# Expert weights split in three pieces at other places, the head reordered, the second pair's copies moved: an attention and expert layer on eight cores

## The chip, the cores and the metric

The kernel runs on all 8 cores of one Trainium2 chip. Each core does the same program on 4 of the 32 samples; nothing is exchanged between the cores. The metric is device time in microseconds (us) of the slowest core. Engines are called TensorE (PE in the profile, its weight loads PEld), VectorE (DVE), ScalarE (ACT), GpSimd (POOL) and SyncE (SP, which here only issues transfers).

## What is computed

```python
def reference(x, ...):                       # x: 32 x 375 x 64
    h = _L0_tok_ref(x, score_proj)           # keep the 187 tokens of highest score, each times sigmoid(score)
    h = h + _L0_attn_ref(_layernorm(h), ...) # 8 heads of width 8, q and k normalised, times a scale,
                                             # plus a relative bias by distance, softmax, values, projection
    h = h + _L0_ffn_ref(_layernorm(h), ...)  # router picks 2 of 8 experts; each expert is 64 -> 128 gelu -> 64
    return h
```

All eight experts are computed for every token, and the router's weights (zero for six of the eight) are applied afterwards. To keep float32 precision with f16 matmuls, an operand is split into a high f16 part and a low f16 part, the difference: the queries, the keys, the expert weights `w1`, the router's weights `wr` and the second bias `b2` are all treated so.

## The kernel before

The work of a core is a list of short steps, written out by hand once for each engine; each engine runs its list strictly in order and waits on semaphores. The order of the calls in the code is therefore the schedule, and an engine that waits at one step holds all that stands behind it.

**Head (0 to about 33 us).** Scores, ranks and one-hot matrices are made for samples b = 0 to 3, then `gather(b)` (L1213, 12 matmuls) collects the kept tokens on TensorE, and ACT copies them out (`gathered_tokens`, L425). The samples are then worked in two groups of two, called pairs here: pair 0 is b = 0 and 1, pair 1 (the second) is b = 2 and 3. For a pair: `moments` (DVE L757, L760), `ln_roots` (ACT L432, L434), `normalise` (DVE L807), `transpose_tokens` (TensorE L1224), queries, keys and values (L1236), and their lengths. For each b: `scale_heads` (DVE L834), `high_parts` and `repeated_parts` (ACT L479, L486), `low_parts` (DVE L844 for b = 0, POOL L351 for the others), `transpose_heads` (TensorE L1255), and the copies out of the accumulators: `queries_turned` (ACT L492), `keys_turned` (ACT L500, two quarters of the keys) and `transposed_keys` (DVE L857, the other two).

**Attention (about 28 to 82 us).** For each b there are eight steps `row_max(b, n)` on TensorE (L1275 and L1277, the logits in one orientation), and for each of them `split_max(b, n)` on DVE (L864), which takes the row maximum. Two accumulators alternate, so `row_max(b, n)` waits for `split_max(b, n - 2)`. After four maxima `queries_less_max(b, g)` transposes the queries with the maximum taken in (TensorE L1285), ACT copies them (L505), and `logits(b, u)` (L1301, L1305) follows, eight for a b, with `exps(b, u)` on ACT (L512). `weigh(b, u)` (L1321) multiplies by the values. The results of a b go through `outputs_back` (L1330), `divide` (DVE L872, L874), `normed_outputs` (L1337), `normed_out` (ACT L526) and `project` (L1344), and DVE adds them (`add_attention`, L881).

**Expert weights.** SP loads them after the bias tables. ACT's `high_weights` (L562: w1s L565, wrs L566, b2hi L567) waits for all three loads and stands behind `exps(2, 4)`. DVE's `low_weights` (L996, L997) and `bias_rows` (L1003, L1005) wait for all three of them and stand between `split_max(3, 1)` and `split_max(3, 2)`. The first reader is `route(0)` on TensorE (L1361), at 79 us.

**Experts (80 us to the end).** Layer 1 (`first`, L1370), gelu on ACT (L559), layer 2 (`second`, L1391, L1393), then the weighting and sums on DVE and POOL.

`keep_awake(n)` (L1404) are n matmuls whose result nobody reads; they fill TensorE's idle places in the head.

Of the kernel before, what the change touches and what calls it, by code (L numbers as in the profile page):

```python
# [88 lines left out]
def audio_tower(nc, x, small, weights, row_params, experts, w1_twice, w2_rows, b2_twice, rel_log, out):  # L89
# [7 lines left out]
    with ctx:  # L97
# [6 lines left out]
        def sem(name):  # L104
# [137 lines left out]
            c_small c_weights c_rows m2b_scaled t1_act kT_zero low0_done sooner_done spare""".split()  # L242
# [11 lines left out]
         sooner_done, spare) = [S[n] for n in names]  # L254
# [125 lines left out]
        def _(act):  # L380
# [181 lines left out]
            def high_weights():  # L562

                act.wait_ge(c_moe, 16 * 3)
                nc.scalar.activation(w1s[:, :, 0, :], w1raw[:, :, :], ACT.Copy, scale=WSCALE)  # L565
                nc.scalar.activation(wrs[:, 0, :], wr_raw, ACT.Copy, scale=WSCALE)  # L566
                nc.scalar.activation(b2hi[:, :], b2raw[:, :], ACT.Copy).then_inc(experts_ready, 1)  # L567
# [24 lines left out]
            gathered_tokens(3)  # L592
            queries_turned(0)
            keys_turned(0)
            ln_roots(1)
            high_parts(1)
            repeated_parts(1)

# [5 lines left out]
            normed_tokens(1)  # L604
            exps(0, 2)
            queries_less_max(0, 1)
            exps(0, 3)
# [12 lines left out]
            exps(1, 1)  # L620
            high_parts(2)
            repeated_parts(2)
            exps(1, 2)
            attention_out(0)
            queries_less_max(1, 1)
            exps(1, 3)
            queries_turned(2)
            keys_turned(2)
# [18 lines left out]
            high_weights()  # L647
# [38 lines left out]
        def _(dve):  # L686
# [306 lines left out]
            def low_weights():  # L993

                dve.wait_ge(experts_ready, 1)
                nc.vector.scalar_tensor_tensor(w1s[:, :, 1, :], w1raw[:, :, :], WSCALE, w1s[:, :, 0, :], ALU.mult, ALU.subtract)  # L996
                nc.vector.scalar_tensor_tensor(wrs[:, 1, :], wr_raw, WSCALE, wrs[:, 0, :], ALU.mult,  # L997
                                               ALU.subtract).then_inc(experts_ready, 1)

            def bias_rows():  # L1000

                dve.wait_ge(experts_ready, 2)
                nc.vector.tensor_scalar(b2raw[:, :], b2raw[:, :], ident[0:2, 1:2], None, ALU.mult).then_inc(experts_ready, 1)  # L1003
                dve.wait_ge(experts_ready, 3)
                nc.vector.scalar_tensor_tensor(b2rows[0:2, :], b2hi[:, :], part_sign[:, :], b2raw[:, :], ALU.mult,  # L1005
                                               ALU.add).then_inc(experts_ready, 1)
# [50 lines left out]
            rank_column(3, 2)  # L1057
            for n in range(2, 2 + NEWTON):
                len_step(0, n)
            scale_heads(0)  # L1060
            place_column(3, 0)
            low_parts(0)
            place_column(3, 1)
            place_column(3, 2)
            scale_heads(1)
            moments(2)
# [589 lines left out]
```

## Time and profile before

| | us |
|---|---|
| median of 3 runs | 110.07 |
| their range | 109.85 to 113.12 |
| time of the profiled execution | 109.89 |
| span on its slowest core, core 6 | 108.2 |
| spans of the eight cores | 106.2 to 108.2 |
| busy on core 6: TensorE, DVE, ACT, POOL | 94.0, 77.5, 58.9, 20.9 |

The profiled execution's own time, 109.89, is the span of its slowest core, 108.2, and 1.7 around it. The profile is of core 6. Busy time of TensorE includes the fillers, and the ends of matmuls are modelled: a matmul's duration covers its passage through the array, and the next one starts before it ends. A bracket behind a row of the timeline is the engine's idle time just before it, and the work that ended it. PEclk is the clock granted to TensorE, as a share of the full 2.4 GHz; its other level, 0.50, is 1.2 GHz.

### The profile page before, as it was taken

Reading aid. Unit: us, or ns where it says so; the run is one execution under the profiler, and the core shown is the slowest. Engines: PE = TensorE matmul, PEld = TensorE weight load, DVE = VectorE, ACT = ScalarE, POOL = GpSimd, SP = SyncE. Lnnn points to the kernel's source line nnn. Section 1 sums busy time; section 2 is a strip of 40 time slices with the busy share of each in tenths; the row PEclk is TensorE's granted clock in tenths of the full one; section 3 lists DMA queues with packets and bytes.
Section 4 is the critical chain, followed back from the end, with each engine's and each line's share of the span. In section 5 each row is a group of like instructions: output and inputs, shape, how many; then the busy total and the mean of one; then the engine's idle time right before and its main releaser. Section 6 shows DMA issues by size and latency. Waiting matters only on the chain.

```text
span 108.2 us, 2549 instructions; the slowest of 8 cores (106.2 to 108.2 us)
## 1 busy us (share of the span) xinstructions
PE 94.0 (87%) x913; PEld 70.5 (65%) x913; DVE 77.5 (72%) x265; ACT 58.9 (54%) x157; POOL 20.9 (19%) x57
## 2 busy tenths in 40 slices
PE   1999998997989999968999943999798999999960
PEld 1765896996778766545855822645575688798750
DVE  5769969998898537654472567547776789999382
ACT  3982712543826766575876571125569765647130
POOL 7560300010040000030400000000000006678810
PEclk9999999999999999999999996569999999999996
DMA  2610340694000000000000000000000000000000
GB/s 45 108 51 2 88 85 0 169 279 174 0 3 0 0 6 0 0 3 0 0 6 0 0 0 0 6 0 0 0 0 6 0 3 0 9 15 16 17 13 14
DMA packets 4514, 3.02 MB, mean 28 GB/s; under 512 B 1251, under 2 KB 4243, under 8 KB 4501
## 3 DMA queue, kind: packets, MB, share of 16 engines
q1 hardware_dynamic: 4351, 2.81, 10.4%
q10 hardware_dynamic: 150, 0.04, 0.5%
q8 instruction: 7, 0.11, 0.5%
q14 instruction: 6, 0.05, 0.2%
HBM read 2.65 MB, written 0.21 MB: 26 GB/s over the span
## 4 chain that ended last, share of the span: by engine, by line
PE 60%; DVE 23%; ACT 7%; issue 5%; POOL 2%; ACTq 0%; POOLq 0%; DVEq 0%
PE s L1301 8%; PE s L1404 7%; PE s L1393 6%; PE s L1275 5%; PE s L1305 4%; PE s L1277 4%; DVE stack L864 4%; PE MB L1321 3%; PE s L1370 2%; PE s L1421 2%; PE s L1236 2%; PE s L1196 2%; DVE yw L981 2%; DVE n_z L911 2%; PE s L1285 1%
## 5 line engine op out<-in xcount | busy, mean ns | idle before, releaser
L864 DVE TENSOR_REDUCE stack<-s 94x2 f16<-94x374 f32 x32 | 17.0, 546 | 13.0 <-PE s L1277 12.8
L512 ACT ACTIVATE P<-s 94x376 f32<-94x376 f32 (+1 forms) x32 | 15.2, 478 | 15.9 <-PE s L1305 12.6
L1301 PE MATMUL s<-bias_k,flip 96*94 96x376 f16 (+1 forms) x64 | 16.7, 344 | 0.0
L372 POOL TENSOR_TENSOR yw<-yw 94x256 f32<-94x256 f32 (+2 forms) x18 | 9.1, 505 | 38.9 <-DVE yw L981 37.9
L1404 PE MATMUL s<-ident 128*128 128x128 f16 (+1 forms) x178 | 14.2, 236 | 2.3 <-POOL ident L318 2.3
L1404 PEld LDWEIGHTS s<-ident 128*128 128x128 f16 (+1 forms) x178 | 12.5, 109 | 3.5 <-POOL ident L318 2.3
L559 ACT ACTIVATE hT<-s,experts_p 128x188 f32<-128x188 f32 x32 | 11.2, 421 | 3.5 <-PE s L1370 3.4
L1275 PE MATMUL s<-bias_q,flip 96*94 96x374 f16 x32 | 11.3, 352 | 1.3 <-ACT qT L492 0.6
L1277 PE MATMUL s<-kT,qT 128*94 128x374 f16 x32 | 10.9, 341 | 0.0
L1305 PE MATMUL s<-qT,kT 128*94 128x188 f16 (+1 forms) x64 | 10.9, 252 | 0.0
L1305 PEld LDWEIGHTS s<-qT,kT 128*94 128x94 f16 (+1 forms) x64 | 8.3, 129 | 2.9
L1393 PE MATMUL s<-w,hT 128*94 128x64 f32 x96 | 10.0, 249 | 0.0
L1393 PEld LDWEIGHTS s<-w,hT 128*94 128x94 f32 x96 | 8.8, 162 | 1.4 <-issue 1.1
L1301 PEld LDWEIGHTS s<-bias_k,flip 96*94 96x94 f16 (+1 forms) x64 | 7.1, 132 | 2.5 <-issue 0.6
L1321 PE MATMUL MB<-P,V 93*32 93x188 f32 (+1 forms) x128 | 8.3, 345 | 0.0
L1370 PE MATMUL s<-xsT,w1s 128*128 128x188 f16 x64 | 7.8, 245 | 0.3 <-ACT hT L559 0.3
L351 POOL TENSOR_TENSOR stack<-qn,stack 94x128 f16<-94x128 f32 x6 | 2.4, 424 | 27.4 <-ACT stack L479 27.4
L1275 PEld LDWEIGHTS s<-bias_q,flip 96*94 96x94 f16 x32 | 4.1, 127 | 4.3 <-issue 1.6
L1370 PEld LDWEIGHTS s<-xsT,w1s 128*128 128x128 f16 x64 | 5.1, 101 | 1.4 <-ACT hT L559 0.7
L743 DVE SCALAR_TENSOR_TENSOR flags<-s,sc,before 125x375 f16<-125x375 f32 x9 | 5.2, 605 | 0.4 <-PE s L1196 0.3
L505 ACT ACTIVATE qT<-s 128x188 f16<-128x188 f16 x8 | 2.6, 322 | 5.1 <-PE s L1285 5.0
L1285 PE MATMUL s<-ident,stack 94*128 94x94 f16 x16 | 2.1, 222 | 3.3 <-DVE stack L864 3.2
(189 smaller groups left out, 173.0 us busy)
## 6 DMA issues: line engine op xcount, KB each, us to landing
bias_k<-bias_scratch SPq DMA_DIRECT2D x2, 423.0 KB, 6.7
w1raw<-w_twice_dram SPq DMA_DIRECT2D x1, 512.0 KB
bias_q<-bias_scratch SPq DMA_DIRECT2D x1, 421.5 KB, 4.8
X<-in_x_dram SPq DMA_DIRECT2D x4, 90.0 KB, 3.6
w<-w_rows_dram SPq DMA_DIRECT2D x1, 256.0 KB, 6.2
out_dram<-yo SPq DMA_DIRECT2D x4, 23.5 KB
out_dram<-yo SPq DMA_DIRECT2D x4, 23.2 KB
w_all<-weights_dram SPq DMA_DIRECT2D x1, 65.0 KB
```

The costliest lines, as they stand in the source:

```text
L372: nc.gpsimd.tensor_tensor(yw[:, m, 0:half, :], yw[:, m, 0:half, :], yw[:, m, half:2 * half, :], ALU.add).then_inc(y_sum, 1)
L512: nc.scalar.activation(P[0:rows, pair, 2 * k:2 * k + 2, :].rearrange("p j l -> p (j l)"), s2[0:rows, 512 * k:512 * k + 2 * LQ], ACT.Exp, s ...
L559: nc.scalar.activation(hT[:, e, 2 * b:2 * b + 2, :].rearrange("p t l -> p (t l)"), layer1[n % 4][:, 0:LQ], ACT.Gelu, bias=b1c[:, e:e + 1], ...
L864: nc.vector.tensor_reduce(stack[:, b, half, 0, 2 * j:2 * j + 2, 24:25], s1[0:HALF, 512 * (n % 2):512 * (n % 2) + 2 * NSEL].rearrange("p (h ...
L1275: mm(o.rearrange("p (h m) -> p h m", h=2), flip16[:, :], bias_q[:, 2 * j:2 * j + 2, shear:shear + NSEL], start=True, stop=False)
L1277: mm(o.rearrange("p (h m) -> p h m", h=2), qT1[:, b, g, half * HALF:(half + 1) * HALF], kT[:, b, g, hh:hh + 2, 0:NSEL], start=False, stop= ...
L1301: mm(s2[0:rows, at:at + 2 * LQ].rearrange("p (h l) -> p h l", h=2), flip16[:, 0:rows], bias_k[:, part, h0:h0 + 2, shear:shear + LQ], start ...
L1305: last = mm(s2[0:rows, at + j * LQ:at + (j + 1) * LQ], kT[:, b, g, 2 * k + j, tile * HALF:tile * HALF + rows], qT2[:, g, :], start=False, ...
L1321: last = mm(MB[QW * hh:QW * hh + QW, g * LQ:(g + 1) * LQ], V[0:rows, b, tile, 4 * g + hh, :], P[0:rows, u, hh, :], start=tile == 0, stop=t ...
L1370: last = mm(layer1[n % 4][:, 0:LQ], w1s[:, e, part, :], xsT[:, 2 * b:2 * b + 2, :].rearrange("p t l -> p (t l)"), start=part == 0, stop=pa ...
L1393: last = mm(o[:, (e - at) * C:(e - at + 1) * C], hT[:, e, m, :], w2[:, e, :], start=False, stop=True, skip_group_check=True)
L1404: mm(bank[:, 0:128], operand[:, :], operand[:, :], start=True, stop=True)
```

## The change

- ACT's conversion of the weights is cut in two: w1 and wr (`high_weights`) go to the head, behind `ln_roots(1)` and ahead of `queries_less_max(0, 0)`; b2 (`high_biases`) goes behind `exps(1, 3)`.
- DVE's `low_weights` is cut in two halves of four experts, ahead of and behind `split_max(1, 2)`; `bias_rows` goes behind `split_max(2, 7)`. New semaphores stand for the one that counted all of them.
- In the head `gather(3)` moves on TensorE from ahead of `transpose_heads(0)` to between `row_max(0, 0)` and `row_max(0, 1)`; ten fillers fewer stand there. On DVE `rank_column(3, 2)`, `low_parts(0)`, `transposed_keys(0)`, the moments and the first maxima change places; on ACT `gathered_tokens(3)` and `ln_roots(1)` move back. `transpose_tokens(1)` moves behind `queries_less_max(0, 1)`.
- For b = 2, ACT makes `high_parts` and `repeated_parts` ahead of `exps(1, 1)`, and `queries_turned` and `keys_turned` ahead of `exps(1, 3)`.

The diff, without the lists of semaphore names:

```diff
--- before.py
+++ after.py
...
@@ -563,8 +564,11 @@
 
                 act.wait_ge(c_moe, 16 * 3)
                 nc.scalar.activation(w1s[:, :, 0, :], w1raw[:, :, :], ACT.Copy, scale=WSCALE)
-                nc.scalar.activation(wrs[:, 0, :], wr_raw, ACT.Copy, scale=WSCALE)
-                nc.scalar.activation(b2hi[:, :], b2raw[:, :], ACT.Copy).then_inc(experts_ready, 1)
+                nc.scalar.activation(wrs[:, 0, :], wr_raw, ACT.Copy, scale=WSCALE).then_inc(experts_ready, 1)
+
+            def high_biases():
+
+                nc.scalar.activation(b2hi[:, :], b2raw[:, :], ACT.Copy).then_inc(b2_done, 1)
 
             empty_values()
             hidden_bias(1)
@@ -589,21 +593,22 @@
             gathered_tokens(2)
             high_parts(0)
             repeated_parts(0)
-            gathered_tokens(3)
             queries_turned(0)
             keys_turned(0)
-            ln_roots(1)
+            gathered_tokens(3)
             high_parts(1)
             repeated_parts(1)
+            ln_roots(1)
+            high_weights()
 
             queries_less_max(0, 0)
             queries_turned(1)
             exps(0, 0)
             keys_turned(1)
             exps(0, 1)
-            normed_tokens(1)
             exps(0, 2)
             queries_less_max(0, 1)
+            normed_tokens(1)
             exps(0, 3)
             exps(0, 4)
             squares(2)
@@ -617,15 +622,16 @@
             exps(0, 7)
 
             exps(1, 0)
-            exps(1, 1)
             high_parts(2)
             repeated_parts(2)
+            exps(1, 1)
             exps(1, 2)
             attention_out(0)
+            queries_turned(2)
             queries_less_max(1, 1)
+            keys_turned(2)
             exps(1, 3)
-            queries_turned(2)
-            keys_turned(2)
+            high_biases()
             exps(1, 4)
             normed_out(0)
             high_parts(3)
@@ -644,7 +650,6 @@
             queries_less_max(2, 1)
             exps(2, 3)
             exps(2, 4)
-            high_weights()
             normed_out(1)
             exps(2, 5)
             exps(2, 6)
@@ -990,20 +995,22 @@
                 nc.vector.tensor_reduce(yo[:, m // 2, m % 2, :].rearrange("p (d o) -> p d o", o=1),
                                         yw[:, m, :, :].rearrange("p e d -> p d e"), AX.X, ALU.add).then_inc(y_last, 1)
 
-            def low_weights():
-
-                dve.wait_ge(experts_ready, 1)
-                nc.vector.scalar_tensor_tensor(w1s[:, :, 1, :], w1raw[:, :, :], WSCALE, w1s[:, :, 0, :], ALU.mult, ALU.subtract)
-                nc.vector.scalar_tensor_tensor(wrs[:, 1, :], wr_raw, WSCALE, wrs[:, 0, :], ALU.mult,
-                                               ALU.subtract).then_inc(experts_ready, 1)
+            def low_weights(half):
+
+                if half == 0:
+                    dve.wait_ge(experts_ready, 1)
+                    nc.vector.scalar_tensor_tensor(wrs[:, 1, :], wr_raw, WSCALE, wrs[:, 0, :], ALU.mult, ALU.subtract)
+                e = slice(half * E // 2, (half + 1) * E // 2)
+                nc.vector.scalar_tensor_tensor(w1s[:, e, 1, :], w1raw[:, e, :], WSCALE, w1s[:, e, 0, :], ALU.mult,
+                                               ALU.subtract).then_inc(low_done, 1)
 
             def bias_rows():
 
-                dve.wait_ge(experts_ready, 2)
-                nc.vector.tensor_scalar(b2raw[:, :], b2raw[:, :], ident[0:2, 1:2], None, ALU.mult).then_inc(experts_ready, 1)
-                dve.wait_ge(experts_ready, 3)
+                dve.wait_ge(b2_done, 1)
+                nc.vector.tensor_scalar(b2raw[:, :], b2raw[:, :], ident[0:2, 1:2], None, ALU.mult).then_inc(b2_masked, 1)
+                dve.wait_ge(b2_masked, 1)
                 nc.vector.scalar_tensor_tensor(b2rows[0:2, :], b2hi[:, :], part_sign[:, :], b2raw[:, :], ALU.mult,
-                                               ALU.add).then_inc(experts_ready, 1)
+                                               ALU.add).then_inc(b2_masked, 1)
 
             def attention_out(b):
 
@@ -1054,29 +1061,28 @@
             len_step(0, 0)
             len_step(0, 1)
             rank_column(3, 1)
-            rank_column(3, 2)
             for n in range(2, 2 + NEWTON):
                 len_step(0, n)
             scale_heads(0)
+            rank_column(3, 2)
+            low_parts(0)
             place_column(3, 0)
-            low_parts(0)
+            for hh in range(2):
+                transposed_keys(0, hh)
             place_column(3, 1)
             place_column(3, 2)
             scale_heads(1)
+            split_max(0, 0)
             moments(2)
-            for hh in range(2):
-                transposed_keys(0, hh)
+            split_max(0, 1)
+            split_max(0, 2)
+            split_max(0, 3)
             moments(3)
             ln_step(1, 0)
-
-            split_max(0, 0)
-            split_max(0, 1)
+            split_max(0, 4)
             for n in range(1, 1 + NEWTON):
                 ln_step(1, n)
-            split_max(0, 2)
-            split_max(0, 3)
             normalise(1)
-            split_max(0, 4)
             split_max(0, 5)
             transposed_keys(1, 0)
             transposed_keys(1, 1)
@@ -1085,7 +1091,9 @@
 
             split_max(1, 0)
             split_max(1, 1)
+            low_weights(0)
             split_max(1, 2)
+            low_weights(1)
             len_step(1, 0)
             len_step(1, 1)
             split_max(1, 3)
@@ -1112,12 +1120,11 @@
                 transposed_keys(3, hh)
             split_max(2, 6)
             split_max(2, 7)
+            bias_rows()
 
             split_max(3, 0)
             divide(1)
             split_max(3, 1)
-            low_weights()
-            bias_rows()
             split_max(3, 2)
             split_max(3, 3)
             add_attention(1)
@@ -1439,18 +1446,16 @@
             queries_keys_values(1)
             keep_awake(4)
             gather(2)
-            keep_awake(46)
-            gather(3)
-            keep_awake(2)
+            keep_awake(44)
             transpose_heads(0)
             keep_awake(12)
 
             pe.wait_ge(const_pool, 10)
             pe.wait_ge(q_loaded, 16)
             row_max(0, 0)
+            gather(3)
+            row_max(0, 1)
             keep_awake(4)
-            row_max(0, 1)
-            keep_awake(6)
             row_max(0, 2)
             keep_awake(6)
             row_max(0, 3)
@@ -1464,11 +1469,11 @@
             keep_awake(6, bank=MB)
             logits(0, 0)
             row_max(0, 6)
-            transpose_tokens(1)
             logits(0, 1)
             row_max(0, 7)
             logits(0, 2)
             queries_less_max(0, 1)
+            transpose_tokens(1)
             logits(0, 3)
 
             row_max(1, 0)
@@ -1566,7 +1571,9 @@
 
 
             pe.wait_ge(c_moe2, 16)
-            pe.wait_ge(experts_ready, 4)
+            pe.wait_ge(experts_ready, 1)
+            pe.wait_ge(low_done, 2)
+            pe.wait_ge(b2_masked, 2)
             pe.wait_ge(t1_out, 2 * B)
             pe.wait_ge(t1_act, 2 * B)
             pe.wait_ge(neg_max, 8 * B)
```

## Rows read from the trace of the kernel before

**Rows 1.** Spans of the cores: span and mean granted TensorE clock.

```profile
core 0: 106.5 us, clock 0.971
core 6: 108.2 us, clock 0.961
```

**Rows 2.** Timeline, TensorE, core 6, 62 to 78 us: start, duration, line, operation, idle before.

```profile
63.43 0.55 PE L1344 MATMUL MB<-w_all,onT 65*94 65x64 f32 x4 [0.61 <-ACT onT L526]
66.76 0.34 PE L1285 MATMUL s<-ident,stack 94*128 94x94 f16 x2 [2.79 <-DVE stack L864]
72.99 0.36 PE L1275 MATMUL s<-bias_q,flip 96*94 96x374 f16 x1
77.53 0.32 PE L1337 MATMUL MB<-ident,on 94*64 94x94 f32 x2 [0.76 <-DVE on L874]
```

**Rows 3.** Timeline, ACT, core 6, 61 to 63 us.

```profile
61.51 1.04 ACT L565 ACTIVATE w1s<-w1raw 128x1024 f16<-128x1024 f32 x1
62.56 0.61 ACT L567 ACTIVATE b2hi<-b2raw 2x512 f16<-2x512 f32 x1
```

**Rows 4.** Timeline, DVE, core 6, 63 to 67 us.

```profile
63.20 1.23 DVE L996 SCALAR_TENSOR_TENSOR w1s<-w1raw,w1s 128x1024 f16<-128x1024 f32 x1 [1.58 <-ACT b2hi L567]
65.72 0.99 DVE L864 TENSOR_REDUCE stack<-s 94x2 f16<-94x374 f32 x2
```

**Rows 5.** Busy time by stretch, core 6: us, PE, PEld, DVE, ACT, POOL, PEclk, DMA share, GB/s.

```profile
65.50:66.00 0.50, 0.00 (x0) 0.00 (x0) 0.50 (x2) 0.00 (x0) 0.00 (x0) 0.51 0.00 0
```

**Rows 6.** Timeline, TensorE, core 0, 66 to 72 us.

```profile
66.10 0.26 PE L1285 MATMUL s<-ident,stack 94*128 94x94 f16 x2 [2.79 <-DVE stack L864]
71.35 0.36 PE L1275 MATMUL s<-bias_q,flip 96*94 96x374 f16 x1
```

**Rows 7.** Timeline, ACT, core 6, the key copies of b = 2.

```profile
48.69 0.98 ACT L500 ACTIVATE kT<-MA 32x376 f16<-32x376 f16 x2
```

**Rows 8.** Timeline, TensorE, core 6, the first two row maxima of b = 2.

```profile
48.72 0.36 PE L1275 MATMUL s<-bias_q,flip 96*94 96x374 f16 x1 [0.56 <-ACT qT L492]
49.72 0.36 PE L1275 MATMUL s<-bias_q,flip 96*94 96x374 f16 x1 [0.48 <-ACT kT L500]
```

**Rows 9.** Timeline, DVE, core 6, two idle places, at 37.8 and at 57.9 us.

```profile
38.54 0.55 DVE L864 TENSOR_REDUCE stack<-s 94x2 f16<-94x374 f32 x1 [0.78 <-PE s L1277]
59.83 0.55 DVE L864 TENSOR_REDUCE stack<-s 94x2 f16<-94x374 f32 x1 [1.98 <-PE s L1277]
```

**Rows 10.** Timeline, TensorE, core 6, 25 to 33 us.

```profile
25.75 1.17 PE L1213 MATMUL MB<-X,onehot 125*94 125x64 f32 x10 [0.53 <-DVE onehot L750]
26.87 0.33 PE L1255 MATMUL s<-ident,stack 94*128 94x94 f16 x4
28.27 0.33 PE L1275 MATMUL s<-bias_q,flip 96*94 96x374 f16 x1 [0.23 <-DVE kT L857]
29.68 0.36 PE L1275 MATMUL s<-bias_q,flip 96*94 96x374 f16 x1
32.91 0.48 PE L1301 MATMUL s<-bias_k,flip 96*94 96x376 f16 x2
```

**Rows 11.** Timeline, DVE, core 6, 22 to 32 us.

```profile
22.73 0.60 DVE L743 SCALAR_TENSOR_TENSOR flags<-MB,sc,before 125x375 f16<-125x375 f32 x1
24.92 0.49 DVE L844 TENSOR_TENSOR stack<-qn,stack 94x128 f16<-94x128 f32 x2 [0.19 <-ACT stack L479]
28.16 0.35 DVE L757 BATCH_NORM_STATS2 stats<-hsel 94x6 f32<-94x64 f32 x2
30.78 1.00 DVE L864 TENSOR_REDUCE stack<-s 94x2 f16<-94x374 f32 x2
```

**Rows 12.** Timeline, ACT, core 6, 29 to 33 us.

```profile
29.25 0.20 ACT L434 ACTIVATE ln_y<-ln_y 94x4 f32<-94x4 f32 x1
32.13 0.33 ACT L505 ACTIVATE qT<-s 128x188 f16<-128x188 f16 x1 [1.97 <-PE s L1285]
```

**Rows 13.** Busy time by stretch, core 6, after the loads; columns as in rows 5.

```profile
27.00:28.00 1.00, 1.00 (x21) 0.87 (x18) 0.56 (x2) 0.80 (x3) 0.00 (x0) 1.00 0.00 0
```

More of the change, by code:

```diff
@@ L241, in audio_tower @@
             gelu_done y_ready y_read y_sum y_out h_copied y_last out_done half_ready half_weighed
-            c_small c_weights c_rows m2b_scaled t1_act kT_zero low0_done sooner_done spare""".split()
+            c_small c_weights c_rows m2b_scaled t1_act kT_zero low0_done sooner_done low_done
+            b2_done b2_masked spare""".split()
         S = {n: sem(n) for n in names}
@@ L253, in audio_tower @@
          half_ready, half_weighed, c_small, c_weights, c_rows, m2b_scaled, t1_act, kT_zero, low0_done,
-         sooner_done, spare) = [S[n] for n in names]
+         sooner_done, low_done, b2_done, b2_masked, spare) = [S[n] for n in names]
         gates = (gates0, gates1, gates2)
```

## The prediction

> **What bounds the kernel now.** I read the spans of the cores first, then the chain of waits, then the timelines of the places where the chain leaves TensorE, and last the busy time and clock in short stretches.
>
> Most cores are like core 0, and core 6 is 1.7 us longer [rows 1]. The chain that ended last is mostly TensorE, and the page shows that engine nearly filled from 50 us to the end but for one hole. There, on core 6, TensorE waits 0.61 and then 2.79 us, the second time for a row maximum [rows 2]. The maximum is late for a reason outside attention: ACT starts the weights' high parts at 61.51 and is at b2 until 63.17 [rows 3]; DVE waits 1.58 us for the last of the three, works on the weights from 63.20, and only at 65.72 takes the two maxima that TensorE wants [rows 4]. So the chain runs ACT weights, DVE weights, maxima, `queries_less_max(3, 0)` at 66.76.
>
> The hole has a second price. TensorE's clock falls to 0.5 in its course [rows 5], and on core 6 its matmuls are at the slow pitch until about 72.5. From `queries_less_max(3, 0)` to the first matmul of `row_max(3, 7)` core 6 takes 72.99 - 66.76 = 6.23 us [rows 2], core 0, whose clock fell later in the same stretch and rose sooner, 71.35 - 66.10 = 5.25 [rows 6].
>
> The two other places where TensorE waits are small: for the copies of b = 2 at 48 to 50 us [rows 7, 8], and in the head.
>
> **Part 1: the weights leave the hole.** Without them `split_max(3, 2)` and `(3, 3)` run as soon as `row_max(3, 3)` is through, about 62.95, and `normed_out(1)` no longer stands behind `high_weights` on ACT, so `project(1)` starts at 62.65 instead of 63.43 (the wait of 0.61 goes, the issue around it too). It takes 0.31, so `queries_less_max(3, 0)` starts at 63.0 instead of 66.76: 3.76 us off. The hole is under 0.1 us then, so the clock has no reason to fall. At full clock the same matmuls to `row_max(3, 7)` are 0.09 + 0.48 (logits) + 0.65 (two maxima) + 0.58 + 0.45 + 0.36 + 0.59 + 0.45 (logits, weigh, a maximum, logits, weigh, with the gaps that the same pairs show ten us sooner), 3.65 us. Against 6.23 that gives back 2.6 on core 6, and against 5.25 it gives 1.6 on core 0. DVE keeps up: in these 3.65 us it has two maxima, 1.2 us of moments and one more maximum. What comes next is the wait of 0.76 for DVE's `divide(2)` [rows 2]. From `row_max(3, 7)` to it are 77.53 - 72.99 = 4.54 us, already at full clock, so that stretch stays as it is.
>
> **Where the weights go.** On DVE the first half stands where 0.78 us were idle and `bias_rows` where 1.98 were [rows 9]. Between 63.20 and 65.72 the whole lot took 2.52 us [rows 4]: w1 1.14 of it, wr 0.10, `bias_rows` 1.2. Half of w1 is between 0.57 (half of it) and 0.73 (the small wr operation's 0.16 on top), so the first place takes 0.67 to 0.83 against 0.78, and a maximum comes at most 0.05 late, whose accumulator is wanted 2 us later. The second half is behind `split_max(1, 2)`, where DVE waited for ACT's squares for about 1.0 us. `bias_rows` has 0.8 us to spare. Hence nothing for DVE; if the cover were gone, w1's two halves and wr would cost up to 1.56 and `bias_rows` 1.2. On ACT b2, 0.52, stands where it waited over 1 us for logits. Nothing again.
>
> The row for w1 on DVE is 1.23 us for 1024 elements in a partition [rows 4]. The Trainium skill, "VectorE: DVE Perf Modes", section on the TRN2 errata, says that an operation from SBUF pays a fixed extra per instruction and that many small tiles pay it each time, which speaks against the cut; by the formula that it gives for a float32 tensor_tensor add, (N + 151)/0.96 ns, a half takes an estimated 0.69 us and two 1.38, 0.15 more than the one. By that rule the sum would be 102.9 while idle time covers it and 103.05 if it did not.
>
> **Part 2: the copies of b = 2.** ACT's high parts go ahead of `exps(1, 1)`, so POOL is done before TensorE asks: a wait of 0.43 us before `transpose_heads(2)` goes. Then `queries_turned(2)` starts at 47.1 instead of 48.20, `queries_less_max(1, 1)` follows, and the two key copies at 47.9 instead of 48.69, 0.98 us for both [rows 7]. `row_max(2, 1)` starts at 48.9 instead of 49.72 [rows 8]: 0.8 off. Behind the copies stands `exps(1, 3)`, half a microsecond later relative to its logits, and `logits(1, 5)` asks for it only at 50.2, a microsecond after it is done. POOL's low parts of b = 3 move forward by as much and are through 0.2 before TensorE comes. From 50 to 60 us TensorE is full, so the 0.8 stays. Bounds: 0 (if POOL or ACT eats it) and 1.0 (both waits [rows 8]).
>
> **Part 3: the head.** `transpose_heads(0)` no longer stands behind `gather(3)`, 1.17 us of matmuls behind the last one-hots [rows 10]. It now waits for `low_parts(0)` on DVE. That operation was at 24.92; ahead of it goes a place column (0.37) and comes the rank column (0.60 [rows 11]), but `scale_heads(0)` itself is 0.35 sooner because the rank column no longer precedes it. I get 24.6 to 25.1 and the transposes at 25.2 instead of 26.87, and `row_max(0, 0)`, 1.40 behind [rows 10], at 26.6. Then `gather(3)` stands between: `row_max(0, 1)` at 28.0, `(0, 2)` at 28.7 and `(0, 3)` at 29.4, at the pitch of 0.70 that 28.27 and 29.68 show [rows 10]. The Newton steps no longer stand between the maxima on DVE, so the fourth ends at 29.4 + 0.5 + 0.55 = 30.45 instead of 31.78 [rows 11]: 1.3 sooner.
>
> But ACT now has `ln_roots(1)` and `high_weights` ahead of its copy `queries_less_max(0, 0)`. `moments(3)` starts at 30.37. From there to the end of the second root are 1.29 us (28.16 to 29.45 [rows 11, 12]), so ACT is free at 31.6. The two weight operations take 62.56 - 61.51 = 1.05 [rows 3], the copy 0.33 [rows 12], and `logits(0, 0)` starts at 33.0 to 33.1 instead of 32.91 [rows 10]. The earlier maxima are spent on a wait of some 1.4 us on TensorE, for ACT. Behind it `exps(0, 1)` waits too, and `transpose_tokens(1)` fills that. I take 0.13 us lost. Bounds: 1.26 gained (all of it, logits at 31.65) and 0.5 lost (ACT's copy itself comes 0.5 later, 32.62 for 32.13 [rows 12]). The loads are no obstacle: nothing moves after 27 us [rows 13].
>
> **The sum.** Against the profiled execution's own time, 109.89: -0.8 (part 2), -3.76 and -2.6 (part 1), +0.13 (head) = 102.86, say 102.9. The cores like core 0 give 1.0 us less and start 1.7 lower, so core 6 or its like still sets the end. The median of the runs before is 110.07, 0.2 above that execution; I leave it out.
>
> **Rivals.**
> - *The head's gain is kept.* If ACT gets through the roots and weights before the fourth maximum, `logits(0, 0)` comes at 31.65: 102.86 - 1.26 - 0.13 = 101.5. For it: the maxima do come sooner. Against: `moments(3)` stands behind them in DVE's list, and ACT behind that. 0.17.
> - *The clock falls in the head.* The new wait of 1.4 us, in a stretch with gathers and smaller gaps of 0.6 and 0.35 before it, may bring the clock to 0.5, as the hole of 0.61 and 2.79 did [rows 2, 5]. What follows is filled with matmuls, so it would cost as there, 1.6 to 2.6: 104.5 to 105.5. Against: waits of 0.76 left it at full. 0.16.
> - *The clock falls at b = 3 all the same*, or the slow stretch was not the clock but DVE: the 2.6 is not given back, 105.5. 0.08.
> - *No gain: the weights reach ACT too late.* ACT's wait for all three loads now stands in the head, and behind it the first copy of the queries, all logits and all exps. It is free while they land before 31.6; each microsecond later is one lost. From 36.4 on (4.8 later) the result is within 2%; landing at 41.5 gives 102.9 + 9.9 = 112.8, slower. Against: they land by 27 us here [rows 13]. 0.04.
>
> **How the numbers follow.** 0.55 for the forecast, whose own range is 102.2 to 103.6 (part 2's bounds and the DVE cover). The range of 8 in 10 reaches from the first rival to the second: 101.3 to 105.3, leaving out the last two. About 2% is what a measurement of this kernel tells from no change: faster by more 0.96, within it 0.03, slower 0.01.
>
> **What would show it.** Right: no wait over 0.3 us before `queries_less_max(3, 0)`, PEclk at full from 60 to 75 us, `row_max(2, 1)` 0.8 sooner relative to `row_max(1, 7)`, a wait of over 1 us on TensorE before `logits(0, 0)` that ends with ACT's copy. Wrong: `logits(0, 0)` before 32.3, a PEclk of 0.5 between 31 and 40, DVE's weight halves holding a maximum that TensorE waits for, or ACT waiting for a DMA in the head.

## The result

| | before | after |
|---|---|---|
| median on the same chip, us | 110.14 (109.85 to 113.12) | 102.98 (102.84 to 103.07) |
| ratio, 95% interval | | 0.936 [0.933, 0.938] |
| the profiled execution, us | 109.89 | 102.84 |
| span of its slowest core, us | 108.2 (core 6) | 101.1 (core 5) |
| busy: TensorE, DVE, ACT, POOL, us | 94.0, 77.5, 58.9, 20.9 | 90.4, 76.9, 59.0, 21.0 |

A second set of runs of the changed kernel on another occasion (e0 below) gave 102.53, ratio 0.9325 [0.9283, 0.9366]. The forecast was 102.9. In some executions, of the kernel before too, one core or two end about 3 us behind the rest and the time is as much longer, like the 113.12 above; the ratios leave such executions out, the medians do not.

The page of the changed kernel: the clock in 40 slices, and the chain that ended last by engine.

```profile
PEclk9999999999999999999999999999999999999997
...
PE 63%; DVE 21%; ACT 7%; issue 5%; POOL 1%; DVEq 0%; POOLq 0%; ACTq 0%
```

The spans of its cores; [rows 1] answers to them.

```profile
core 0: 100.1 us, clock 0.988
core 5: 101.1 us, clock 0.994
```

The clock is at full in every slice but the last, in which TensorE has nothing left to do. The chain is mostly TensorE still, and the engines do the same work as before; only TensorE's busy time has shrunk by 3.6 us, since matmuls at the slow pitch counted longer, and ten fillers are gone. (The pitch is the time from the start of one matmul to the start of the next; here the slow one goes with a clock of 0.50.) The distance between the slowest core and core 0 was 1.7 us and is 1.0. All of that 1.0 lies ahead of `len_v` (20.45 on core 0, 21.47 on core 5); before, 0.67 lay there and 1.0 came from the longer slow clock.

**Where the time went.** TensorE of core 5, at the places that the prediction named; [rows 2, 8, 10] answer to them.

```profile
32.77 0.52 PE L1308 MATMUL s<-bias_k,flip 96*94 96x376 f16 x2 [1.18 <-ACT qT L506]
...
35.23 0.26 PE L1292 MATMUL s<-ident,stack 94*128 94x94 f16 x2 [0.16 <-DVE stack L869]
...
36.46 0.33 PE L1282 MATMUL s<-bias_q,flip 96*94 96x374 f16 x1
...
49.02 0.36 PE L1282 MATMUL s<-bias_q,flip 96*94 96x374 f16 x1 [0.62 <-ACT kT L501]
...
62.27 0.26 PE L1292 MATMUL s<-ident,stack 94*128 94x94 f16 x2
...
65.92 0.36 PE L1282 MATMUL s<-bias_q,flip 96*94 96x374 f16 x1
...
70.46 0.32 PE L1344 MATMUL MB<-ident,on 94*64 94x94 f32 x2 [0.76 <-DVE on L879]
```

The same engine before, core 6, at the one place that the rows ahead of the prediction lack, `row_max(1, 0)`.

```profile
36.24 0.33 PE L1275 MATMUL s<-bias_q,flip 96*94 96x374 f16 x1
```

DVE's `len_v`, ahead of every edit that acts, is the zero for comparing cores: 21.35 us here, and 21.47 after, in the rows of DVE further down.

```profile
21.35 0.68 DVE L816 TENSOR_REDUCE len_v<-sq 94x64 f32<-94x512 f32 x1 [0.21 <-ACT sq L463]
```

| from, to | before | after | difference | forecast |
|---|---|---|---|---|
| start to `len_v` | 21.35 | 21.47 | +0.12 | 0 |
| to `row_max(1, 0)` | 14.89 | 14.99 | +0.10 | +0.13 |
| to `row_max(2, 1)` | 13.48 | 12.56 | -0.92 | -0.8 |
| to `queries_less_max(3, 0)` | 17.04 | 13.25 | -3.79 | -3.76 |
| to `row_max(3, 7)` | 6.23 | 3.65 | -2.58 | -2.6 |
| to the matmuls after `divide(2)` | 4.54 | 4.54 | 0 | 0 |
| to the end | 30.67 | 30.64 | -0.03 | 0 |
| sum | 108.2 | 101.1 | -7.10 | -7.03 |

The table is the whole result: two terms of the hole, one of the copies, nothing from the head, nothing given back behind. The bracket of 2.79 us before `queries_less_max(3, 0)` is gone, that of 0.76 before `divide(2)`'s reader stands as it was, and the two stretches behind the old hole have full clock:

```profile
60.00:65.00 5.00, 5.00 (x47) 3.87 (x45) 3.73 (x14) 2.67 (x7) 0.00 (x0) 1.00 0.02 3
65.00:70.00 5.00, 4.70 (x49) 2.62 (x47) 4.31 (x21) 2.74 (x9) 0.00 (x0) 1.00 0.00 0
```

The columns are as in [rows 5]. What [rows 2] showed as 6.23 us from `queries_less_max(3, 0)` to `row_max(3, 7)` is 3.65 at the fast pitch.

In the head TensorE waits 1.18 us at 32.77 for ACT's copy. ACT of core 5 there:

```profile
30.93 0.30 ACT L433 ACTIVATE ln_y<-mv,eps 94x4 f32<-94x4 f32 x1 [1.79 <-DVE mv L765]
...
31.37 1.04 ACT L566 ACTIVATE w1s<-w1raw 128x1024 f16<-128x1024 f32 x1
32.32 0.19 ACT L567 ACTIVATE wrs<-experts_p 128x8 f16<-128x8 f32 x1
32.41 0.30 ACT L506 ACTIVATE qT<-s 128x188 f16<-128x188 f16 x1
```

DVE of core 5: `len_v`, the head, and the places where the weights went; [rows 9, 11] answer to them.

```profile
21.47 0.68 DVE L821 TENSOR_REDUCE len_v<-sq 94x64 f32<-94x512 f32 x1 [0.21 <-ACT sq L464]
...
30.21 0.34 DVE L762 BATCH_NORM_STATS2 stats<-hsel 94x6 f32<-94x64 f32 x2
...
32.07 0.98 DVE L812 TENSOR_SCALAR xn<-hsel,mv,ln_y 94x64 f32<-94x64 f32 x4
32.97 0.54 DVE L869 TENSOR_REDUCE stack<-s 94x2 f16<-94x374 f32 x1
33.43 0.71 DVE L862 COPY kT<-MA 32x376 f16<-32x376 f16 x2
34.17 1.00 DVE L869 TENSOR_REDUCE stack<-s 94x2 f16<-94x374 f32 x2
...
37.90 0.15 DVE L1002 SCALAR_TENSOR_TENSOR wrs<-experts_p,wrs 128x8 f16<-128x8 f32 x1
37.97 0.68 DVE L1004 SCALAR_TENSOR_TENSOR w1s<-w1raw,w1s 128x512 f16<-128x512 f32 x1
38.77 0.55 DVE L869 TENSOR_REDUCE stack<-s 94x2 f16<-94x374 f32 x1
39.23 0.68 DVE L1004 SCALAR_TENSOR_TENSOR w1s<-w1raw,w1s 128x512 f16<-128x512 f32 x1
...
59.13 0.55 DVE L869 TENSOR_REDUCE stack<-s 94x2 f16<-94x374 f32 x1 [0.82 <-PE s L1284]
```

ACT goes roots, w1 (1.04), wr (0.19), the copy of the queries, as forecast. DVE's two halves take 0.68 each, the maximum between them starts at 38.77 with no wait, and `bias_rows`, now behind `split_max(2, 7)`, leaves DVE idle for 0.82 us before 59.13, where the forecast had 0.8 to spare.

### The profile page after: what moved, and what is told of

It is laid out like the page before. It is cut to its first block, busy times and chain, and to the rows that moved or that the text cites. A ratio compares the mean times of both kernels' runs of the same rounds, so it can differ in the third digit from the quotient of the medians.

```text
span 101.1 us, 2531 instructions; the slowest of 8 cores (100.0 to 101.1 us)
## 1 busy us (share of the span) xinstructions
PE 90.4 (89%) x903; PEld 68.7 (68%) x903; DVE 76.9 (76%) x266; ACT 59.0 (58%) x157; POOL 21.0 (21%) x57
## 4 chain that ended last, share of the span: by engine, by line
PE 63%; DVE 21%; ACT 7%; issue 5%; POOL 1%; DVEq 0%; POOLq 0%; ACTq 0%
PE s L1308 8%; PE s L1411 7%; PE s L1400 6%; PE s L1282 5%; PE s L1284 4%; PE s L1312 4%; PE MB L1328 4%; PE s L1428 2%; PE s L1377 2%; PE s L1243 2%; DVE stack L869 2%; PE s L1203 2%; DVE yw L986 2%; DVE n_z L916 2%; PE MB L1400 1%
## 5 line engine op out<-in xcount | busy, mean ns | idle before, releaser
L1308 PE MATMUL s<-bias_k,flip 96*94 96x376 f16 (+1 forms) x64 | 15.7, 325 | 1.2 <-ACT qT L506 1.2
L1411 PE MATMUL s<-ident 128*128 128x128 f16 (+1 forms) x168 | 13.3, 237 | 2.3 <-POOL ident L319 2.3
L1411 PEld LDWEIGHTS s<-ident 128*128 128x128 f16 (+1 forms) x168 | 11.8, 110 | 3.3 <-POOL ident L319 2.3
L1282 PE MATMUL s<-bias_q,flip 96*94 96x374 f16 x32 | 10.6, 332 | 0.9 <-ACT kT L501 0.6
L1312 PE MATMUL s<-qT,kT 128*94 128x188 f16 (+1 forms) x64 | 10.4, 243 | 0.0
L1284 PE MATMUL s<-kT,qT 128*94 128x374 f16 x32 | 10.3, 323 | 0.0
L1312 PEld LDWEIGHTS s<-qT,kT 128*94 128x94 f16 (+1 forms) x64 | 7.8, 122 | 2.4
L986 DVE TENSOR_TENSOR yw<-s,wfull 94x512 f32<-94x512 f32 (+1 forms) x6 | 3.8, 638 | 1.4 <-PE s L1400 1.4
L1328 PEld LDWEIGHTS MB<-P,V 93*32 93x32 f32 (+1 forms) x128 | 2.7, 108 | 2.6 <-issue 1.0
```

What stands on the lines that cost most here:

```text
L1282: mm(o.rearrange("p (h m) -> p h m", h=2), flip16[:, :], bias_q[:, 2 * j:2 * j + 2, shear:shear + NSEL], start=True, stop=False)
L1284: mm(o.rearrange("p (h m) -> p h m", h=2), qT1[:, b, g, half * HALF:(half + 1) * HALF], kT[:, b, g, hh:hh + 2, 0:NSEL], start=False, stop= ...
L1308: mm(s2[0:rows, at:at + 2 * LQ].rearrange("p (h l) -> p h l", h=2), flip16[:, 0:rows], bias_k[:, part, h0:h0 + 2, shear:shear + LQ], start ...
L1312: last = mm(s2[0:rows, at + j * LQ:at + (j + 1) * LQ], kT[:, b, g, 2 * k + j, tile * HALF:tile * HALF + rows], qT2[:, g, :], start=False, ...
L1328: last = mm(MB[QW * hh:QW * hh + QW, g * LQ:(g + 1) * LQ], V[0:rows, b, tile, 4 * g + hh, :], P[0:rows, u, hh, :], start=tile == 0, stop=t ...
L1411: mm(bank[:, 0:128], operand[:, :], operand[:, :], start=True, stop=True)
```

## The experiments

All times are medians, and the kernel before ran beside each on the same chip (110.17 to 110.28). The theory to test was the prediction's (T1), against rivals for each term. In the diffs the lists are the order of the calls on one engine.

**e1, the weights alone.** The kernel before with the three pieces of the weights moved; head and copies as before.

```diff
 # ACT
 repeated_parts(1)
+high_weights()
 queries_less_max(0, 0)
...
 keys_turned(2)
+high_biases()
...
 exps(2, 4)
-high_weights()
 # DVE
 split_max(1, 1)
+low_weights(0)
 split_max(1, 2)
+low_weights(1)
...
 split_max(2, 7)
+bias_rows()
...
 split_max(3, 1)
-low_weights()
-bias_rows()
```

> The kernel before with only the weights' three pieces moved; head and copies of b = 2 in their old order. Theory (the hole and its slow clock are the whole of the large gain, and the weights fit into idle time of ACT and DVE): 109.9 - 3.8 - 2.6 = 103.5 us, TensorE at full clock from 60 to 75 us, and no cost in the head, where ACT was idle for 1.97 us before queries_less_max(0, 0). Rival A (the three parts only work together, since the weights need the room that the new head makes): 104.5 us or more, with a wait for ACT's copy before logits(0, 0). Rival B (the copies of b = 2 add nothing): 102.9.

Measured: 103.83, ratio 0.941 [0.933, 0.950]. No core shows a low clock behind the head. TensorE, core 3, the slowest:

```profile
63.24 0.26 PE L1293 MATMUL s<-ident,stack 94*128 94x94 f16 x2
```

No bracket: no wait. `queries_less_max(3, 0)` is 41.63 us behind `len_v`, before 45.41. So the moved weights alone bring 6.4 of the 7.2 us, and they fit the old head too: on core 0 `logits(0, 0)` starts at 32.20, before at 32.24.

**e2, the head alone.** The weights stay in the hole, with wr ahead of w1 on DVE and w1 there in two operations, as in the changed kernel's code; so too in e3 and e10. The head is that of the change on all three engines, less `high_weights`; the core of it:

```diff
 # TensorE
-keep_awake(46)
-gather(3)
-keep_awake(2)
+keep_awake(44)
 transpose_heads(0)
...
 row_max(0, 0)
-keep_awake(4)
+gather(3)
 row_max(0, 1)
 # DVE
 scale_heads(1)
+split_max(0, 0)
 moments(2)
...
+split_max(0, 1)
+split_max(0, 2)
+split_max(0, 3)
 moments(3)
 ...
```

> The kernel before with only the head's new order; all weight work stays behind exps(2, 4) and split_max(3, 1), the low half still in two pieces. Theory (the new order makes the maxima sooner and only the weights on ACT take it away again): logits(0, 0) at about 31.7 on a core where it was at 32.9, but row_max(0, 7) still waits for the maximum behind normalise(1), so 0.5 to 0.9 us of it stays: 109.1 us. Rival (the order itself gains nothing): 110.0.

Measured: 112.20 (111.71 to 115.09), ratio 1.018 [1.009, 1.027]: no gain, rather a loss. TensorE of core 0, where `logits(0, 0)` starts at 30.93, 1.3 us sooner than before:

```profile
30.93 0.52 PE L1308 MATMUL s<-bias_k,flip 96*94 96x376 f16 x2
...
32.77 0.36 PE L1282 MATMUL s<-bias_q,flip 96*94 96x374 f16 x1 [0.35 <-DVE stack L869]
...
34.43 0.26 PE L1292 MATMUL s<-ident,stack 94*128 94x94 f16 x2 [0.65 <-DVE stack L869]
```

The lead is gone by 34.43: TensorE now waits 0.35 and 0.65 us for row maxima, and `row_max(1, 0)` starts 14.98 us behind `len_v`, before 14.89. So the reordered head gains nothing even where ACT has no weights to convert. What made it slower lies behind the hole, as in e3: on core 5 `queries_less_max(3, 0)` still comes 0.46 us sooner behind `len_v` than before, and the span is 110.0 against 108.2 of core 6 before.

**e3, the copies of b = 2 alone.**

```diff
 # ACT
 exps(1, 0)
-exps(1, 1)
 high_parts(2)
 repeated_parts(2)
+exps(1, 1)
 exps(1, 2)
 attention_out(0)
-queries_less_max(1, 1)
-exps(1, 3)
 queries_turned(2)
+queries_less_max(1, 1)
 keys_turned(2)
+exps(1, 3)
```

> The kernel before with only the copies of b = 2 sooner. Theory: row_max(2, 1) 0.9 us sooner behind row_max(1, 7) and all of it kept to the end: 109.0 us. Rival (the 0.9 is lost in the hole at 63 us, which waits for the weights): it is not, since the weights stand behind exps(2, 4) and come sooner too; if it were, 109.9.

Measured: 110.49 (110.34 to 110.60), the same as before (110.28), where 109.0 was expected. The spans and clocks of its cores:

```profile
core 0: 103.5 us, clock 0.986
core 5: 108.6 us, clock 0.936
```

`row_max(2, 1)` comes 27.46 to 27.47 us behind `len_v` on every core, before 28.37: the 0.9 is there. The hole is shorter too, since DVE's w1 no longer waits for b2; core 5:

```profile
64.63 0.34 PE L1293 MATMUL s<-ident,stack 94*128 94x94 f16 x2 [2.22 <-DVE stack L869]
```

That is 43.94 us behind `len_v` for 45.41, so 1.5 us are won ahead of this row, and core 0 keeps them to its end. But behind the hole the clock is low for 0 us on core 0, 3.4 on core 1, 6.8 on 3 and 4, and 13.7 on 2, 5, 6 and 7; in the profiled execution before it was 3.4 on six cores and 6.8 on two. One stretch of core 5, columns as in [rows 5]:

```profile
70.00:75.00 5.00, 5.00 (x36) 1.90 (x35) 2.94 (x14) 1.34 (x5) 0.00 (x0) 0.50 0.00 0
```

TensorE is filled there, and its clock is still 0.50. In e2 the same: 3.4 us on core 0 (span 106.0), 6.8 on five cores, 13.7 on cores 5 and 7 (110.0). So while the hole stands, the slowest core's clock decides, and a microsecond won ahead of the hole can be swallowed. What makes the slow stretch longer isn't shown: e2 and e3 share the new order of DVE's weights and with it the hole of 2.22 us, and no run has that order alone with the hole open.

**e4, fillers in the hole.** The kernel before, with matmuls that nobody reads at the place of the wait.

```diff
 # TensorE
 project(1)
+keep_awake(45)
 queries_less_max(3, 0)
```

> The kernel before, with 45 matmuls that nobody reads put ahead of queries_less_max(3, 0), where TensorE waited 2.79 us for the weights. The weights stay where they were. Theory (the clock's fall has a price of its own, 2.6 us on core 6): the hole stays 3.8 us long but the clock stays at 1.00, so 109.9 - 2.6 = 107.3 us. Rival (the slow stretch behind the hole is DVE's or ACT's): 109.9, or more by the fillers.

Measured: 107.57, ratio 0.975 [0.968, 0.982]. TensorE of core 7, the slowest:

```profile
64.08 2.68 PE L1404 MATMUL s<-ident 128*128 128x128 f16 x45
...
67.02 0.26 PE L1285 MATMUL s<-ident,stack 94*128 94x94 f16 x2 [0.27 <-DVE stack L864]
```

The 2.68 us of fillers stand where the idle time was, `queries_less_max(3, 0)` comes no sooner (45.41 us behind `len_v`, as in [rows 2]), and the clock is at full on all cores. From there to `row_max(3, 7)` are 3.66 us instead of 6.23. That alone takes 2.7 us off the median: the clock's price, apart from the wait's, and the 2.6 of the sum.

**e10, the copies with the fillers.** e3 with the hole filled.

```diff
 # TensorE, on top of e3
 project(1)
+keep_awake(36)
 queries_less_max(3, 0)
```

> The run with the copies alone, which came out at 110.5 and had cores whose clock stayed low for 3.4, 6.8 or 13.7 us behind the hole, with 36 matmuls that nobody reads put into the hole. Theory (the copies give 0.9 us on every core and the clock took it back on the slowest): no core's clock falls, and against the kernel before with fillers, 107.57, it is 0.9 us less for the copies and 0.57 less for the sooner start of DVE's half: 106.1 us. Rival (the 0.9 is lost somewhere else): 107.0 or more.

Measured: 106.40 (106.09 to 106.55), ratio 0.966 [0.963, 0.969], spans 103.3 to 104.2, no low clock. TensorE, core 2, the slowest:

```profile
65.37 0.26 PE L1293 MATMUL s<-ident,stack 94*128 94x94 f16 x2 [0.20 <-DVE stack L869]
```

Against e4, which ran on another occasion, the median is 1.17 less. The traces are more exact: this row is 43.91 us behind `len_v`, in e4 45.41, 1.50 less, of which 0.57 is the hole (2.22 us without fillers instead of 2.79) and 0.93 the copies. They do gain once the clock cannot take it back.

**e0, the changed kernel again**, beside e5, e6 and e7.

> The changed kernel itself, once more, as the neighbour of the next three on the same chip: 103.0 us.

Measured: 102.53 (102.25 to 102.96). Two sets of this kernel, on two occasions, differ by 0.45, so smaller differences between kernels are read from the traces.

**e5, the weights ahead of the roots on ACT.**

```diff
 # ACT
 repeated_parts(1)
-ln_roots(1)
 high_weights()
+ln_roots(1)
 queries_less_max(0, 0)
```

> The changed kernel with one line moved: high_weights ahead of ln_roots(1) on ACT, where ACT waits 1.79 us for the moments. Theory T1, the prediction's (the head's gain is spent on ACT's wait for the roots and the weights, so it comes back once the weights are out of that chain): the wait of 1.18 us before logits(0, 0) goes and the time falls by about 1 us, to 102.0. Theory T2, from the run with the head alone (ACT and DVE bind alike: behind normalise(1) and transposed_keys(1), split_max(0, 5) and (0, 7) are as late as before): logits(0, 0) 1.1 us sooner, but waits of 0.35 and 0.65 us for maxima appear behind it, and the time stays at 103.0.

Measured: 102.85, ratio 0.935 [0.932, 0.938]. TensorE of core 4:

```profile
31.77 0.52 PE L1308 MATMUL s<-bias_k,flip 96*94 96x376 f16 x2
...
33.62 0.36 PE L1282 MATMUL s<-bias_q,flip 96*94 96x374 f16 x1 [0.35 <-DVE stack L869]
...
35.28 0.26 PE L1292 MATMUL s<-ident,stack 94*128 94x94 f16 x2 [0.66 <-DVE stack L869]
...
36.50 0.33 PE L1282 MATMUL s<-bias_q,flip 96*94 96x374 f16 x1
```

`logits(0, 0)` starts at 31.77 with no wait, 1.0 us sooner than at 32.77 in the changed kernel, and all of it goes in waits for maxima, the same pair as in e2; `row_max(1, 0)` is at 36.50, after at 36.46. This refutes what the prediction said of the head: ACT's wait is not by itself what spends the earlier maxima, since they are spent without it too.

**e6, the maxima first on DVE too.**

```diff
 # DVE, on top of e5
 split_max(0, 4)
+split_max(0, 5)
 for n in range(1, 1 + NEWTON):
     ln_step(1, n)
 normalise(1)
-split_max(0, 5)
-transposed_keys(1, 0)
-transposed_keys(1, 1)
 split_max(0, 6)
 split_max(0, 7)
+transposed_keys(1, 0)
+transposed_keys(1, 1)
```

> As the last one, and on DVE split_max(0, 5) goes ahead of the Newton steps and normalise(1), and transposed_keys(1) behind split_max(0, 7). T2: both waits for maxima shrink, row_max(1, 0) comes 0.7 to 1.0 us sooner than in the changed kernel, and all of it is kept: 102.1 us. T1: no more than the last run gave. If something else binds the stretch (exps(0, 1) behind keys_turned(1) on ACT), half of it: 102.5.

Measured: 101.91 (101.68 to 101.97), ratio 0.926 [0.923, 0.929], and in a second set, e6_again, 102.04 (101.74 to 102.18), ratio 0.927 [0.924, 0.929].

> The kernel of e6_maxima_first once more, as the neighbour of the next ones on the same chip: 101.9 us.

TensorE of core 2:

```profile
31.61 0.52 PE L1308 MATMUL s<-bias_k,flip 96*94 96x376 f16 x2
...
34.32 0.26 PE L1292 MATMUL s<-ident,stack 94*128 94x94 f16 x2 [0.41 <-DVE stack L869]
...
35.55 0.33 PE L1282 MATMUL s<-bias_q,flip 96*94 96x374 f16 x1
```

DVE of the same core, with the maxima in pairs ahead of the keys' copies (34.18):

```profile
33.27 1.00 DVE L869 TENSOR_REDUCE stack<-s 94x2 f16<-94x374 f32 x2
34.18 0.71 DVE L862 COPY kT<-MA 32x376 f16<-32x376 f16 x2
```

The pair of waits is one of 0.41 now, `row_max(1, 0)` comes at 35.55 for 36.46, and `row_max(2, 1)` 26.76 us behind `len_v`, after 27.55: 0.8 of the head's 1.3. This version beats both kernels: the changed one beside it (e0) by 0.6 us, and in the second set e8, which is as fast as the changed one, by 0.8. ACT's order alone had brought nothing (e5); DVE's alone wasn't tried.

**e9, the tokens last.** On top of e5 an attempt on the rest of the 1.3.

```diff
 # DVE
 split_max(0, 4)
+split_max(0, 5)
 for n in range(1, 1 + NEWTON):
     ln_step(1, n)
-normalise(1)
-split_max(0, 5)
-transposed_keys(1, 0)
-transposed_keys(1, 1)
 split_max(0, 6)
 split_max(0, 7)
+transposed_keys(1, 0)
+transposed_keys(1, 1)
+normalise(1)
 # TensorE
 queries_less_max(0, 1)
-transpose_tokens(1)
...
 logits(0, 4)
-queries_keys_values(2)
+transpose_tokens(1)
 row_max(1, 2)
+queries_keys_values(2)
 # ACT
-normed_tokens(1)
 exps(0, 3)
 exps(0, 4)
+normed_tokens(1)
```

> As e6_maxima_first, and further: on DVE the Newton steps stay, then split_max(0, 6) and (0, 7), the key copies, and normalise(1) last; transpose_tokens(1) goes behind logits(0, 4), and queries_keys_values(2) behind row_max(1, 2). If DVE is what still holds the stretch (0.41 us before queries_less_max(0, 1) in e6), TensorE comes to logits(0, 5) another 0.5 to 0.8 us sooner: 101.3 us. Rival (ACT's exps(0, 1), behind keys_turned(1), takes the place): 101.9, with a wait for ACT before logits(0, 3). Second rival (the tokens come so late that the queries of b = 2 and with them transpose_heads(2) wait): 102.3 or more.

Measured: 105.29, of 105.37, 105.26, 105.32 and one of 102.39: a miss. The order gains nothing: on core 0 of the profiled one `row_max(2, 1)` comes 26.99 us behind `len_v`, 0.23 later than in e6, and the execution without a late core, 102.39, is 0.35 above e6_again. The wait for a maximum before `queries_less_max(0, 1)` is down to 0.16 us, but a new one stands before the queries, keys and values, for the tokens that ACT now copies later:

```profile
36.61 0.86 PE L1243 MATMUL MA<-w_all,xnT 65*94 65x192 f32 x4 [0.38 <-ACT xnT L457]
```

And in the three longer executions one or two cores are 3 us behind the rest, 103.6 against 99.7 to 100.6 in the profiled one. What made them late lies ahead of every edit: `len_v` is at 24.51 on core 1 and 20.77 on core 0. TensorE of core 1, one of the two:

```profile
13.54 3.19 PE L1411 MATMUL s<-ident 128*128 128x128 f16 x28
```

The same fillers on core 0:

```profile
11.22 1.73 PE L1411 MATMUL s<-ident 128*128 128x128 f16 x28
```

Core 1's busy time and clock in the same place, columns as in [rows 5]:

```profile
14.00:16.00 2.00, 2.00 (x22) 2.00 (x21) 1.16 (x6) 0.16 (x2) 0.00 (x0) 1.00 0.28 72
```

28 matmuls take 3.19 us on core 1 and 1.73 on core 0, at a PEclk of 1.00 in the row. Why the start was at the slow pitch for longer in three of the four executions of this kernel stays open. Its order need not have a part in it: a core as late as that stands also in one execution each of e1 (105.0 against at most 101.5), of e4 (108.8 against 105.7) and of the kernel before beside e0 (111.4 against 108.4). None of these was profiled, so whether they were late for the same reason isn't known.

**e7, the wait of the head doubled.** The changed kernel with a second conversion of w1 on ACT, into a tensor that nobody reads.

```diff
 nc.scalar.activation(w1s[:, :, 0, :], w1raw[:, :, :], ACT.Copy, scale=WSCALE)
+nc.scalar.activation(w1x[:, :, :], w1raw[:, :, :], ACT.Copy, scale=WSCALE)
```

> The changed kernel with ACT's conversion of w1 done a second time, into a tensor that nobody reads. Output as the reference's. Theory (in the changed kernel ACT's path to queries_less_max(0, 0) sets the head, DVE's has 0.2 us of slack at most): the second conversion's 0.95 us is all on the path, 103.9 us, and the wait before logits(0, 0) grows from 1.18 to 2.1 us. It also tells whether a single wait of 2.1 us lowers the clock: if it does on some cores, 105 us or more. Rival (the head isn't on the path, since TensorE catches up later): 103.0.

Measured: 106.33, of 104.71, 104.87, 107.79 and 107.80. TensorE of core 0:

```profile
32.87 0.59 PE L1310 MATMUL s<-bias_k,flip 96*94 96x376 f16 x2 [2.12 <-ACT qT L507]
```

Its busy time and clock behind the wait:

```profile
33.00:34.00 1.00, 1.00 (x6) 0.78 (x6) 0.30 (x1) 0.37 (x2) 0.00 (x0) 0.59 0.00 0
34.00:35.00 1.00, 1.00 (x6) 0.66 (x5) 0.55 (x1) 0.95 (x3) 0.00 (x0) 0.50 0.00 0
```

TensorE is busy throughout and the clock is low. The wait is 2.12 instead of 1.18, and the clock falls on all eight cores, for about 3.4 us each. On core 0 `row_max(2, 1)` comes 2.23 us later behind `len_v`: 0.94 of wait, the rest, 1.29, of clock. So of the two cases that were expected it is the one with the clock, and the two shorter executions are 2.3 above the changed kernel beside them (e0). It does not fall every time: in the executions of 104.71 and 107.79 core 6 has a mean clock of 0.997 and 0.996 and a span of 101.3 and 101.2, where the other cores have 0.975 to 0.984 and 102.4 or more. In the two at 107.8 one core has a span 3.0 us or more above the others. The profile is of neither, so what lengthened that core isn't known.

**e8, the low half of w1 in one piece on DVE.**

```diff
 # DVE, on top of the changed kernel
 split_max(1, 1)
-low_weights(0)
+low_weights()
 split_max(1, 2)
-low_weights(1)
```

> The changed kernel with DVE's low half of w1 in one piece, ahead of split_max(1, 2), in place of two. Theory (the maximum that it holds up has an accumulator that is wanted 2 us later): the maximum comes 0.5 us late and nobody waits, 102.9 us; the one operation takes 1.23 us against two of 0.68. Rival (the cut is what keeps TensorE running): a wait of 0.4 us or more before a row maximum of b = 1, 103.3.

Measured: 102.88, ratio 0.934 [0.931, 0.938], as the changed kernel. DVE of core 1, the slowest:

```profile
38.16 1.21 DVE L1002 SCALAR_TENSOR_TENSOR w1s<-w1raw,w1s 128x1024 f16<-128x1024 f32 x1
39.29 0.54 DVE L869 TENSOR_REDUCE stack<-s 94x2 f16<-94x374 f32 x1
```

The maximum comes at 39.29 instead of 38.77, and TensorE does not wait for it. The cut in two buys nothing here.

## Why the prediction was right, and where it was not

- **The hole** (3.76; measured 3.79) was right in its cause: e1 takes it away with the weights alone.
- **The clock** (2.6; 2.58) was right in size and cause: e4 leaves the wait, takes the low clock away, and gets 2.7. The rival that the stretch was slow for DVE's sake falls with it. What the prediction did not see is that the low stretch has no fixed length. It counted two lengths, those of [rows 2] and [rows 6]; in e2 and e3 it was up to 13.7 us. For the changed kernel that made no difference, as the hole is gone.
- **The copies** (0.8; 0.92) were about right, with one wait of 0.62 us for the keys left at 49.02. The gain shows on every core of e3 and in e10, and not in e3's time.
- **The head** (+0.13; +0.10) had the right size and a wrong reason. The step that failed is in part 3: "The earlier maxima are spent on a wait of some 1.4 us on TensorE, for ACT." The wait is there, 1.18 us, ended by ACT's copy. But it is not by itself what spends them. Take it away by order (e5) or with the weights (e2), and the same time goes at `row_max(0, 7)` and `queries_less_max(0, 1)`. DVE has no idle time from 29.75 to 35.17: `split_max(0, 5)` stands behind `normalise(1)`, at 32.97, and `split_max(0, 6)` and `(0, 7)` behind `transposed_keys(1)`, at 34.17, and TensorE's row at 35.23 follows the last of them at once. The prediction put DVE's list against the first four maxima only. Both orders together (e6) get 0.8 us. DVE's alone would get some 0.16 by an estimate from the rows: that is all that TensorE waits for it in the changed kernel, at 35.23. For the same reason the rival that the head's gain is kept, with ACT as its only condition, could not have come out at 101.5.
- `logits(0, 0)` came at 32.77, forecast 33.0 to 33.1: `moments(3)` started at 30.21 instead of 30.37, and ACT turned to w1 at 31.37 instead of 31.6; from there to the matmul are 1.40, forecast 1.38. That 0.3 was spent like the rest.
- **The clock in the head** did not fall at 1.18 us. It did on all eight cores at 2.12 (e7), so this rival's mechanism is real and 0.9 us of wait away.
- **The loads** were no obstacle: the 1.79 us before ACT's root at 30.93 end with DVE's `mv`, not with a transfer, and w1 at 31.37 has no bracket. In e5 ACT converts w1 at 29.09 on core 4, without a wait as well.
- **DVE's halves**: 0.68 each, 1.36 together, against 1.21 for the whole in e8, 0.15 for the cut. The Trainium skill, "VectorE: DVE Perf Modes", section on the TRN2 errata, gave an estimated 0.15 by its formula with a fixed term for each operation. The trace agrees. Idle time covers it, so the sum did not have it. The prediction had wr too small: its 1.14, 0.10 and 1.2 make 2.44 and not its 2.52, as wr starts at 64.34 before and the next operation at 64.54. So the first place took 0.87 us (37.90 to 38.77), and 0.83 was to be the most. The maximum behind it starts 2.31 us behind `row_max(1, 0)`, before 2.30, so nothing came of it.
- **The range** of the forecast alone, 102.2 to 103.6, does not follow from what it names: part 2's bounds of 0 and 1.0 give 102.7 to 103.7, and the cover on DVE can only add. The result lies in both.

Of my expectations, those of e2 and e3 missed for one reason, the clock behind the hole: e2's for DVE's part in the head besides. That of e7 was 105 us or more with the clock, and the shorter two of the four were at 104.7 and 104.9. That of e9 missed in the order and in the time.

## What to carry to other kernels

A wait of TensorE can cost twice, its length and the slow matmuls behind it. Fillers in the wait tell the two apart in one run, and while such a hole stands, small gains ahead of it can't be judged by the time of the slowest core: fill it first, or read them from a stage on a core whose clock did not fall. And when a wait ends with one engine, look up when the other engines that feed the next few steps would have let them go; here ACT's order alone brought nothing, and with DVE's it brought 0.8 us.

## What was not expected

- The low clock behind one hole lasted 0, 3.4, 6.8 or 13.7 us from core to core of one execution (e3), with TensorE nearly filled behind it on all of them.
- A single wait of 2.12 us was enough for the fall on all eight cores of the profiled execution, and on seven in two others (e7); in the changed kernel, e0 and e8, with 1.17 to 1.18, none fell.
- At the start matmuls ran at the slow pitch while the rows gave PEclk 1.00, on two cores of e9 until about 17 us. Read the pitch of equal matmuls, not the column alone.
